# Node positions from the first destination of each tile, a last super tile handed over in quarters, and a bfloat16 product in the edge walk of a graph network

## What was changed

The search for the node positions takes the histogram's place. The first destination of each of the 416 tiles is counted into a small matrix in the table stage, its running sum gives for each node the tile in which its first edge can lie (`rank`), GpSimd gathers that tile's 128 destinations for each of the 25 node blocks, and VectorE counts in the first eight groups of the walk those below the node. The last super tile's gathers signal one semaphore per quarter (`late0` to `late3`), and TensorE waits for a quarter at a time. The product `lhs2` by rates, 2 rows in float32, becomes one of 18 rows in bfloat16 (three parts of each operand, the six pairings that matter, twice three rows loaded); VectorE splits the rates after the table stage. The border tiles' indices are made in the first walk too, and GpSimd starts the gathers of `kv_over` after the last score product.

```diff
...
-    rate_d = dram("rate_d", (2, EP))
+    rate_d = dram("rate_d", (6, EP), BF16)
...
+    dst_d = dram("dst_d", (T, P))
...
+        rate16 = node[0:Q, ROW:4 * ROW].bitcast(BF16).rearrange("p (a c) -> p a c", c=ROW)
...
+        rank_rows = [t[:, :].bitcast(F32)[:, i * P:(i + 1) * P] for t in (*src16, oh16[1], oh16[0]) for i in range(4)]
+        rank_rows += [wk[:, i * P:(i + 1) * P] for i in range(8)] + [node[:, 2 * NW + ET * KV:2 * NW + ET * KV + P]]
...
+                             *((lhs[r:r + 3, :], A["L1_gnn_ta_w1"].to_broadcast([3, P])) for r in (0, 6, 12)),
+                             *((lhs[r:r + 3, :], spread(A["L1_gnn_ta_b1"], 3)) for r in (3, 9, 15)),
...
-                sp.dma_start(rate_d.rearrange("a (q c) -> q a c", c=ROW), ef[:, 0:7:6, :]).then_inc(S("ef_out"), 16)
+                sp.wait_ge(S("ef_rows"), 3)
+                sp.dma_start(rate_d.rearrange("a (q c) -> q a c", c=ROW), rate16).then_inc(S("ef_out"), 16)
...
+            sp.wait_ge(S("ef_rows"), 1)
+            sp.dma_start(dst_d.rearrange("(q k) p -> q (k p)", k=TPR), ef[:, 0, :]).then_inc(S("ef_out"), 16)
...
-            def walk1(i, h, first):
+            def walk1(i, h, first, last=False):
                 s = 2 * i + h
                 if not first:
                     sp.wait_ge(S("m1"), (s - 1) * GPS)
-                sp.dma_start(rateb[h], rate_d[:, ds(s * GPS * ROW, GPS * ROW)]).then_inc(S(f"rate_in{h}"), 16)
-                sp.wait_ge(S(f"got{h}"), (i + 1) * 16 * SUP)
+                sp.dma_start(rateb[h], rate_d.rearrange("a (s n) -> a s n", n=GPS * ROW)[:, ds(s, 1), :].rearrange("a s n -> a (s n)").unsqueeze(0).to_broadcast([3, 6, GPS * ROW])).then_inc(S(f"rate_in{h}"), 16)
+                if last and h == 1:
+                    for q in range(GPS):
+                        sp.wait_ge(S(f"late{q}"), 64)
+                else:
+                    sp.wait_ge(S(f"got{h}"), (i + 1) * 16 * SUP)
                 sp.dma_start(v_spill[ds(s, 1), :, :].rearrange("a p (j f) -> p (a j) f", f=P),
                              kv_buf[h][:, :, P:KV]).then_inc(S(f"spill{h}"), 16)
...
-                                            bass.IndirectOffsetOnAxis(ap=idx[:, h * SUP + j:h * SUP + j + 1], axis=0)).then_inc(S(f"got{h}"), 16)
-
+                                            bass.IndirectOffsetOnAxis(ap=idx[:, h * SUP + j:h * SUP + j + 1], axis=0)).then_inc(
+                                                S(f"late{j // TPR}" if last and h == 1 else f"got{h}"), 16)
+
+            pool.wait_ge(S("ends"), 1)
+            pool.wait_ge(S("ef_out"), 16)
+            for b in range(NB):
+                if b == 16:
+                    pool.wait_ge(S("rvar"), 1)
+                pool.indirect_dma_start(rank_rows[b], None, dst_d,
+                                        bass.IndirectOffsetOnAxis(ap=rank[:, b:b + 1], axis=0)).then_inc(S("rank_in"), 16)
...
-            pool.wait_ge(S("ends"), 5)
+            for h in range(2):
+                walk1(NSUP // 2 - 1, h, False, True)
+
+
+            pool.wait_ge(S("ends"), 2)
+            pool.wait_ge(S("kq"), Q)
             for h in range(2):
                 pool.wait_ge(S(f"spill{h}"), 16 * NSUP // 2)
             for b in range(NB - 1):
                 pool.indirect_dma_start(kv_over[:, b, :], None, kv_table,
-                                        bass.IndirectOffsetOnAxis(ap=idx[:, b:b + 1], axis=0)).then_inc(S("v_over"), 16)
+                                        bass.IndirectOffsetOnAxis(ap=idx[:, 2 * SUP + b:2 * SUP + b + 1], axis=0)).then_inc(S("v_over"), 16)
...
+                if b == RANK_AT:
+                    pe.wait_ge(S("rank_dve"), 1)
+                    pe.wait_ge(S("k_sb"), NG)
+                    for k in range(TPR):
+                        mm = pe.matmul(bank(6)[:, 0:NB], oh16[0][0:Q, k * P:(k + 1) * P], ohh[0][0:Q, k, :], start=(k == 0), stop=(k == TPR - 1))
+                    mm.then_inc(S("rank_pe"), 1)
+                if b == RANK_AT + 2:
+                    pe.wait_ge(S("rank_dve"), 2)
+                    pe.matmul(bank(6)[:, 32:32 + NB], tri[:, :], deg[:, :], start=True, stop=True)
+                    pe.matmul(bank(6)[:, 64:64 + NB], ones[:, :], deg[:, :], start=True, stop=True).then_inc(S("rank_pe"), 1)
...
-            def walk1(i, first):
+            def walk1(i, first, last=False):
                 for gg in range(2 * GPS):
                     h, g = gg // GPS, 2 * GPS * i + gg
+                    if last and h == 1:
+                        pe.wait_ge(S(f"late{gg - GPS}"), 64)
+                    elif gg % GPS == 0:
+                        pe.wait_ge(S(f"got{h}"), (i + 1) * 16 * SUP)
                     if gg % GPS == 0:
-                        pe.wait_ge(S(f"got{h}"), (i + 1) * 16 * SUP)
                         pe.wait_ge(S(f"rate_in{h}"), 16 * (i + 1))
...
-                    pe.matmul(bank(4), lhs2[:, :], rateb[h][:, gg % GPS * ROW:(gg % GPS + 1) * ROW], start=True, stop=True).then_inc(S("m1"), 1)
+                    pe.matmul(bank(4), lhs16[:, :], rateb[h][:, gg % GPS * ROW:(gg % GPS + 1) * ROW], start=True, stop=True).then_inc(S("m1"), 1)
...
-                    pe.wait_ge(S("oh"), g + 1)
-                    for j in range(TPR):
-                        mm = pe.matmul(bank(7)[:, 0:NB], oh16[gg % 2][:, j * P:(j + 1) * P], ohh[gg % 2][:, j, :],
-                                       start=(first and gg == 0 and j == 0), stop=False, skip_group_check=True)
-                    mm.then_inc(S("hist"), 1)
...
             walk1(0, True)
-            with pe.Fori(1, NSUP // 2) as i:
+            pe.wait_ge(S("rank_dve"), 3)
+            pe.matmul(bank(7)[:, 0:NB], shift[:, :], startf[:, :], start=True, stop=False, skip_group_check=True)
+            pe.matmul(bank(7)[:, 0:NB - 1], corner[:, :], startf[0:1, 1:NB], start=False, stop=True, skip_group_check=True).then_inc(S("rank_pe"), 1)
+            with pe.Fori(1, NSUP // 2 - 1) as i:
                 walk1(i, False)
+            walk1(NSUP // 2 - 1, False, True)
...
-            pe.wait_ge(S("ends"), 1)
-            pe.wait_ge(S("ae"), Q)
-            pe.matmul(bank(6)[:, 0:NB], tri[:, :], deg[:, :], start=True, stop=True)
-            pe.matmul(bank(6)[:, 32:32 + NB], ones[:, :], deg[:, :], start=True, stop=True).then_inc(S("cum"), 1)
...
+                c.did(v.tensor_copy(first16[:, 0, :], ef[:, 5, 0:ROW:P]))
+                step(v.tensor_copy(first16[:, 1, :], ef[:, 2, 0:ROW:P]))
+                c.did(v.tensor_tensor(ohh[0][0:Q, 0:TPR, :], bc(iota16[0:Q, 0:NB], 1, [Q, TPR, NB]), bc(first16[:, 1, :], 2, [Q, TPR, NB]), ALU.is_equal))
+                c.wait()
+                v.tensor_tensor(oh16[0][0:Q, 0:ROW].rearrange("p (j f) -> p j f", f=P), bc(iota16[0:Q, :], 1, [Q, TPR, P]),
+                                bc(first16[:, 0, :], 2, [Q, TPR, P]), ALU.is_equal).then_inc(S("rank_dve"), 1)
...
+                if b == RANK_AT + 1:
+                    v.wait_ge(S("rank_pe"), 1)
+                    v.tensor_copy(deg[:, :], bank(6)[:, 0:NB]).then_inc(S("rank_dve"), 1)
+                if b == RANK_AT + 3:
+                    v.wait_ge(S("rank_pe"), 2)
+                    step(v.tensor_tensor_scan(nb_[:, :], ones[:, 0:NB], bank(6)[:, 64:64 + NB], 0.0, *SUM))
+                    step(v.tensor_tensor(nb_[:, :], nb_[:, :], bank(6)[:, 64:64 + NB], ALU.subtract))
+                    step(v.tensor_tensor(nb_[:, :], nb_[:, :], bank(6)[:, 32:32 + NB], ALU.add))
+                    step(v.tensor_tensor(nb_[:, :], nb_[:, :], deg[:, :], ALU.subtract))
+                    step(v.tensor_scalar(rankf[:, :], nb_[:, :], -1.0, 0.0, ALU.add, ALU.max))
+                    v.tensor_copy(rank[:, :], rankf[:, :]).then_inc(S("ends"), 1)
+                if b == RANK_AT + 4:
+                    c.did(v.tensor_scalar(corner[:, :], iota[0:1, 0:P], float(P - 1), None, ALU.is_equal))
+                    c.did(v.scalar_tensor_tensor(nodeid[:, :], iota[:, 0:NB], float(P), ipart[:, :].to_broadcast([P, NB]), ALU.mult, ALU.subtract))
                 if b == ROOT_AT + 2:
+                    v.wait_ge(S("ef_out"), 16)
                     v.wait_ge(S("rstd0"), 1)
                     step(v.reciprocal(ef[:, 6, :], ef[:, 6, :]))
-                    v.tensor_tensor(ef[:, 0, :], ef[:, 6, :], EW, ALU.mult).then_inc(S("ef_rows"), 1)
+                    c.did(v.tensor_tensor(ef[:, 0, :], ef[:, 6, :], EW, ALU.mult))
+            v.wait_ge(S("ef_sb"), 6)
+            c.wait()
+            for a in range(2):
+                r = ef[:, 6 * a, :]
+                for k in range(2):
+                    step(v.tensor_copy(rate16[:, 3 * a + k, :], r))
+                    step(v.tensor_tensor(r, r, rate16[:, 3 * a + k, :], ALU.subtract))
+                r = v.tensor_copy(rate16[:, 3 * a + 2, :], r)
+                if a == 0:
+                    c.did(r)
+                else:
+                    r.then_inc(S("ef_rows"), 1)
...
-            def walk1(i, first):
+            v.wait_ge(S("ef_sb"), 6)
+
```

(127 more changed lines are left out.)

47 lines of the change are left out of this document (23 added, 24 removed).

## What the kernel has to compute

```python
dst = jnp.concatenate([_d, _s, _loop])
_o = jnp.argsort(dst, stable=True)
src = src[_o]
dst = dst[_o]
...
# first layer, over h = relu(layernorm(x))
q_dst = Q[dst]
k_src = K[src]
k_t = _type_matmul(k_src, W_edge, edge_type)
scores = jnp.sum(q_dst * k_t, axis=-1) / scale
scores = scores * mu[edge_type]
attn = _sparse_softmax(scores, dst, N)
out = jax.ops.segment_sum(V[src] * attn[:, None], dst, num_segments=N)
...
# second layer: an attention term for each edge, for both GAT layers
tw = edge_time[:, None] @ ta_w1 + ta_b1
tw = jax.nn.relu(layer_norm(tw, ta_ln_w, ta_ln_b))
tw = jnp.clip(jnp.tanh(tw @ ta_w2 + ta_b2), -3.0, 3.0)
# in gat_conv
deg = jax.ops.segment_sum(ones, dst, n)
loop_attr = jax.ops.segment_sum(edge_attr, dst, n) / jnp.maximum(deg, 1.0)[:, None]
alpha = jax.nn.leaky_relu(a_src[src] + a_dst[dst] + a_edge, 0.2)
alpha = jnp.exp(alpha - m[dst])
alpha = alpha / (s[dst] + 1e-16)
out = jax.ops.segment_sum(alpha[:, :, None] * h[src], dst, n)
```

## Baseline

| what | before |
| --- | --- |
| time, median of 3 | 2219.92 us |
| the profiled execution: its time, its span | 2217.45 us, 2215.7 us |
| granted TensorE clock, mean | 0.816 |
| busy share: PE, DVE, POOL, ACT | 70%, 66%, 63%, 31% |
| gathers of the first walk: the first and the last start | 130.1 us, 674.9 us |
| chain that ended last, share of the span: POOL, PE, issue, DVE, DMA | 32%, 27%, 14%, 12%, 10% |

### One profiled run, no edit

How to read it: one execution, slowest core, us unless ns; L and a number is a source line. 1 busy time by engine, 2 the same in 40 slices (tenths; PEclk the granted TensorE clock), 3 DMA queues, 4 the chain that set the end, 5 groups by cost and what they waited for, 6 DMA issues and landing times.

```text
span 2215.7 us, 35063 instructions
## 1 busy us (share of the span) xinstructions
PE 1547.5 (70%) x10188; PEld 1143.2 (52%) x10189; DVE 1469.3 (66%) x4029; ACT 677.1 (31%) x1007; POOL 1390.1 (63%) x1448
## 2 busy tenths in 40 slices
PE   5989998989996388665650588865656504888654
PEld 2644444444443387465550577765556404777553
DVE  5725545545446885767987777755679967777547
ACT  2323333333332454446760100000567601000004
POOL 1057777777773340057777777777577777777772
PEclk9989999999998689675655799987565657999975
DMA  4875555555552586025563422221155534222211
GB/s 113 362 256 155 159 159 150 152 162 145 158 161 65 183 264 208 9 91 143 138 147 77 134 54 53 53 53 34 50 167 138 138 84 163 52 52 53 53 42 30
DMA packets 153056, 269.27 MB, mean 122 GB/s; under 512 B 30211, under 2 KB 97932, under 8 KB 144325
## 3 DMA queue, kind: packets, MB, share of 16 engines
q1 hardware_dynamic: 99500, 151.23, 21.7%
q0 software_dynamic: 51744, 112.80, 19.3%
q10 hardware_dynamic: 1722, 4.07, 0.8%
HBM read 191.17 MB, written 76.81 MB: 121 GB/s over the span
## 4 chain that ended last, share of the span: by engine, by line
POOL 32%; PE 27%; issue 14%; DVE 12%; DMA 10%; ACT 4%; SPq 1%; DVEq 0%; POOLq 0%; ACTq 0%
POOL ring L568 20%; POOL ring L513 11%; PE ps L946 7%; PE ps L961 5%; DMA src<-lo_d 4%; DVE ring L1747 2%; PE ps L846 2%; PE ps L895 2%; PE ps L886 2%; PE ps L865 2%; DMA ring<-kv_table,idx 2%; ACT oh L736 1%; DVE node L1149 1%; ACT oh L738 1%; PE ps L901 1%
## 5 line engine op out<-in xcount | busy, mean ns | idle before, releaser
L568 POOL DMA_INDIRECT ring<-row_table,idx x832 | 815.4, 980 | 253.6 <-issue 250.5
L946 PE MATMUL ps<-ring,wk 128*128 128x128 f32 x3328 | 450.4, 292 | 173.2 <-DVE wk L1758 166.7
L946 PEld LDWEIGHTS ps<-ring,wk 128*128 128x128 f32 x3328 | 412.3, 201 | 211.1 <-issue 210.0
L513 POOL DMA_INDIRECT ring<-kv_table,idx x416 | 405.8, 975 | 129.0 <-issue 126.0
L1758 DVE TENSOR_SCALAR wk<-iota,relbT 128x256 f32<-128x256 f32 x832 | 274.2, 376 | 158.8 <-PE ps L946 154.8
L1062 PE MATMUL ps<-A,oh 128*128 128x100 bf16 x2496 | 205.1, 268 | 132.5 <-ACT oh L738 121.8
L1062 PEld LDWEIGHTS ps<-A,oh 128*128 128x128 bf16 x2496 | 184.7, 133 | 152.8 <-issue 120.0
L1529 DVE COPY ring<-ps 8x512 f32<-8x512 f32 x103 | 69.9, 679 | 200.4 <-PE ps L865 200.4
L1680 DVE TENSOR_REDUCE weights<-wk 128x800 f32 (+1 forms) x104 | 164.1, 1578 | 0.1
L895 PEld LDWEIGHTS ps<-ring 128*128 128x128 f32 x832 | 109.2, 205 | 96.9 <-issue 96.9
L766 ACT ACTIVATE ps<-weights 128x512 f32<-128x512 f32 (+1 forms) x8 | 4.1, 516 | 502.0 <-DVE ring L1747 502.0
(11 more groups left out here) (274 smaller groups left out, 2239.9 us busy)
## 6 DMA issues: line engine op xcount, KB each, us to landing
v_spill<-ring SPq DMA_DIRECT2D x26, 1024.0 KB
ring<-v_spill SPq DMA_DIRECT2D x26, 1024.0 KB, 5.0
src<-lo_d SPq DMA_DIRECT2D x104, 256.0 KB
kv_table<-ring SPq DMA_DIRECT2D x16, 1024.0 KB, 3.9
ring<-row_table,idx POOLq DMA_INDIRECT x832, 2.6
kv_table<-node SPq DMA_DIRECT2D x8, 1024.0 KB, 4.3
ring<-kv_table,idx POOLq DMA_INDIRECT x440, 2.9
starts_d<-node SPq DMA_DIRECT2D x2, 1664.0 KB
```

The lines of the kernel that those rows point to most:

```text
L513: pool.indirect_dma_start(kv_buf[h][:, j, :], None, kv_table, bass.IndirectOffsetOnAxis(ap=idx[:, h * SUP + j:h * SUP + j + 1], axis=0)).t ...
L568: pool.indirect_dma_start(rows[:, s, j, :], None, row_table[l], bass.IndirectOffsetOnAxis(ap=idx[:, s * SUP + j:s * SUP + j + 1], axis=0)) ...
L946: mm = pe.matmul(acc[:, ds(block * P + half * P, P)], onehot[:, half * P:(half + 1) * P], row, start=False, stop=True, skip_group_check=True)
```

## On the chip

The edit saved 1.1% of the run time.

The changed kernel takes 2195.26 us (median of 5 runs, 2192.33 to 2198.93) against 2219.92 us (2212.84 to 2220.93): a ratio of 0.9885 with a 95% interval of 0.9867 to 0.9904. It is faster by about 25 us; the forecast was 14 us, and the time lies just under the stated range.

A forecast was written before the change was run, and what follows sets the result against it. The prediction took GpSimd's gathers, about 1.28 us each, to pace the first walk, with the gain behind the loop: 7 + 6.6 + 2 - 2, some 14 us, giving 2206 us, range 2196 to 2214 us.

The forecast's parts named there:

- The failing step: First walk: matmuls and one-hot work taken out inside the loop give nothing until the last gathers; TensorE just waits more.
- Eight groups at 0.87 us, 7 us: Last two super tiles on TensorE: bfloat16 time product at a quarter of 1.05 us saves 0.87 us a group, 7 us.
- The quarters only let that saving through.: Last super tile: quarters add no gain themselves; without them the last gather would land after TensorE is free.
- The histogram's read-out, 6.6 us: Before softmax: read-out, running sum, border tiles and index copies (700.10 to 707.14 us) leave the chain, about 6.6 us earlier.
- Two small terms of 2 us: After softmax, 2 us gained from less crowding of the spilled values' first load; in the first walk, 2 us of delay.
- The first load of the spilled values: After softmax: this 17.27 us load gains 2 us, as 24 gathers of value rows beside it start earlier.
- the delay of the first walk by the 25 rank gathers: Table stage: 25 more gathers, DMA sharing, small VectorE steps and the split of the rates delay the first walk 2 us.
- The way to the slower side: Table stage: rank gathers or crowding delay the first table gather 32 us, about 2236 us; chance of slower by over 0.2%: 0.06.

## Afterwards

### Why the prediction was too small

**The main cause.** The kernel gains 24.4 us up to the start of softmax, and 14.9 us of that lie inside the first walk, where GpSimd's gathers set the pace: the last gather starts at 660.0 us instead of 674.9. 11.0 us are shorter gathers (416 took 405.8 us before and 394.8 us after). They were long because VectorE built bfloat16 one-hot tiles for the histogram beside them: a gather that started during a 0.68 us build was held until the build ended and took up to 1.47 us instead of 0.95. The change takes those builds out. With the builds alone put back, unused, the gathers took 399.8 us and softmax started 5.4 us later; with the builds and about two thirds of TensorE's old load back (the bfloat16 product done four times), 407.0 us and 16.6 us later, where that load alone left the gathers at 949 ns; with the same busy time of VectorE spent on copies from PSUM nothing changed (394.9 us). The Trainium skill, on its page "SBUF — State Buffer", section "SBUF: two separate sides", says that a VectorE instruction with two SBUF inputs and a GpSimd instruction that reads SBUF lock a shared port pair against each other, and that the one that starts first has it for its whole length. This trace agrees for the builds, which hold a gather to their end. It does not agree for the gathers: a build at 192.40 us kept its 0.68 us inside a gather that had begun at 192.16 us, and a build at 444.85 us, begun 0.01 us ahead of a gather, took 0.73 us.

**The failing step.** The prediction said that the one-hot work and matmuls taken out inside the loop give nothing until the last gathers, and TensorE only waits more. It rightly named GpSimd as what sets the pace, and took the cost of a gather, 1.28 us with its issue, as fixed. It was not: the mean of 967 ns in the forecast's own rows held a share of long gathers, as the median of all 416 is 946 ns. The term was put at 0 and is 14.9 us.

**The rest of the 14.9 us.** GpSimd's wait for TensorE ahead of the third super tile fell from 4.11 to 1.78 us (2.3 us), its 26 small tick instructions from 6.5 to 5.4 us (1.1 us; 6.6 us with the builds alone back, so this too is the builds' cost), and the walk started 0.2 us earlier. With 11.0 us that is 14.6 us. So the lighter TensorE load is worth something inside the loop too, at its start, where the granted clock is 0.84: with the product done four times the last gather started 7.4 us later although no gather was longer. The two costs do not simply add. Builds alone delay the last gather by 5.4 us, the fourfold product alone by 7.4, both by 18.1 us. GpSimd's waits for TensorE ahead of its ticks are 7.8 us with the product alone and 4.9 us with both, so longer gathers hide part of them, but with the slower TensorE more builds fall where they hold a gather for long. So the 11.0 us are what the gathers lost beside the builds at TensorE's old pace, and the quicker TensorE has a share in the gain.

**Eight groups at 0.87 us, 7 us.** A group at full clock went from 4.53 to 3.84 us, by 0.69 us and not 0.87, which is 5.5 us for eight. The product now takes 0.3 to 0.5 us of the chain where a quarter of 1.05 us, 0.26 us, was assumed.

**"The quarters only let that saving through."** They did not even do that. TensorE began the last super tile 5 us before its last gather landed, and then ran into a wait that the forecast missed: SyncE, which works its queue in order, stood waiting for all quarters, and only then issued the store of the edge terms that VectorE's next copy needed. VectorE stood for 7.21 us, TensorE for 3.75 us, and then ran at a granted clock of 0.50 from 671 to 675 us, where it had 1.00 before the wait: three steps of one group took 1.88, 2.01 and 1.55 us instead of 1.02, 1.09 and 0.88. With TensorE made to wait for all quarters softmax started at 682.05 us instead of 682.73; with the store issued ahead of the quarters it started at 678.24 us, and the stretch behind the last gather was 14.0 us shorter than before the change. The forecast's 13.6 us (7 and 6.6) for that stretch is close to what it gives once that wait is gone, but part of this is luck: by the measured sizes it would be 5.5 and 7.0, 12.5 us. With all quarters waited for the stretch is 9.9 us shorter than before, 7.0 for the read-out and 2.8 for the last four groups at 0.69 us, and TensorE begins the last super tile 4.3 us after the last gather's start, as before the change. With the store moved it begins 0.3 us after, which is the other 4 us. As changed, the stretch gave 9.5 us.

**The histogram's read-out, 6.6 us.** This held: the steps from 700.10 to 707.14 us, 7.0 us, are gone, and softmax's first step starts 0.68 us after the start of the last copy of edge terms.

**Two small terms of 2 us.** The first load of the spilled values still takes 17.46 us (17.27 before), though the value gathers start 27 us earlier, so its assumed gain was 0. And the delay of the first walk by the 25 rank gathers was 0: they ran from 82.96 to 114.1 us, while GpSimd would have stood, and the first table gather started at 129.91 us. The way to the slower side did not come about.

**The sum.** Forecast: 7 + 6.6 + 2 - 2, about 14 us. Found: 14.9 us in the walk and 9.5 us behind it, 24.4 us.

**What stays open.** The stages behind softmax's start are unchanged code. In the profiled executions of the changed kernel and its six variants they took 1501 to 1509 us, and 1508.6 us before. From softmax's start to the end of the second walk the kernel before took 169.7 us and the changed kernels 172.5 to 175.0 us; the changed one made this up later. No run was spent on that. With the bfloat16 product done four times the 8.0 us at softmax's start did not show in the median time (2194.83 us against 2195.26); in the profiled execution 3.7 us of it came back behind that mark, and the rest is within the scatter of the executions. How long a gather itself holds what the builds need is not known beyond the cases above.

### What to carry to other kernels

When GpSimd's gathers set the pace, its mean per gather is not a constant: compare the mean with the median, and look for the VectorE instructions that run when the long ones start, those with two SBUF inputs first; removing or rebuilding them pays on the critical path although VectorE is not on it. What such an instruction costs depends on when it falls, so a change of another engine's pace can double it. When a transfer is signalled in parts, follow the in-order queue of every engine that waits for the parts: whatever stands behind the last wait in that queue is late by all of it.

### What the runs showed of the hardware that was not expected

- A gather of 128 rows takes 0.94 to 0.95 us on GpSimd alone and up to 1.47 us if it starts during a bfloat16 `tensor_tensor` of 128x512 with both inputs in SBUF (0.68 us). It ends 0.82 us after that instruction, so by an estimate (0.95 less 0.82) it needs what the instruction holds about 0.13 us after its own start; gathers that started in a build's last 0.12 us were not lengthened. Copies from PSUM of the same total length do nothing.
- These builds are hardly held by a gather: with the builds put back and the bfloat16 time product done four times, 12 of them took 0.72 to 0.75 us instead of 0.68, each begun within 0.03 us of a gather's start, and that gather kept its 0.95 us.
- Two inputs are not the only way. In the GAT layers of the kernel before, gathers that start during a float32 `tensor_scalar` of 128x256 from SBUF (0.35 us) take up to 1.085 us, and each of the 66 longer than 0.975 us ends 0.81 or 0.82 us after it, too. There the other direction shows as well: the 74 of these `tensor_scalar` that start 0.50 to 0.55 us into a gather take 0.52 us on average. In the same layers the 125 gathers that start during a `tensor_reduce` of 128x800 with one SBUF input stay at 0.947 us or less.
- The two builds put back in 96 groups, 96 pairs, cost the gathers 5.0 us with TensorE at 3.84 us a group and 12.2 us at 4.31 us a group: the cost depends on where in a gather's cycle of 1.25 us the builds fall.
- After 3.75 us of idling TensorE's granted clock was 0.50 (1.2 GHz) from 671 to 675 us, and its next two products of 512 columns took 1.88 us together instead of 1.02.
